# Batches 4 to 7 gathered stage by stage, and waits put between fours of indirect transfers

## The diff under test

Three edits, all in GpSimd's program. The gathers of batches 4, 5, 6 and 7 leave the run ahead of the stages, and batch b + 3 is gathered at the head of stage b, for b = 1 to 4. The table gathers from chunk 18 on wait, after chunks 19, 23, 27 and 31, until what was issued has landed. In the second span's scatters GpSimd waits, before chunks 12, 16, 20, 24 and 28, until all scatters of the span so far have landed.

```diff
             def place(i, chunks):
 
                 for c in chunks:
+                    if i and c % 4 == 0:
+                        pool.wait_ge(S["scattered_1"], 16 * (c - FIRST))
                     if c % QC == 0:
                         pool.wait_ge(S["pos_ok"], c // QC + 1)
...
             place(0, range(FIRST))
-            fetch(range(FIRST + 10, NC))
+            for c in range(FIRST + 10, NC):
+                fetch((c,))
+                if c % 4 == 3:
+                    pool.wait_ge(e_got[c // QC], 16 * (c % QC + 1))
             nc.gpsimd.memset(xa[:], 1.0).then_inc(S["xa_set"], 1)
...
-            for b in range(2, B):
-                bring(1, b)
+            bring(1, 2)
+            bring(1, 3)
             n = 0
...
             for b in range(-2, B + 1):
+                if 1 <= b and b + 3 < B:
+                    bring(1, b + 3)
                 if 2 <= b + 2 < B:
                     values(b + 2)
```

## The computation

```python
base_embeds = base_embeddings[token_ids]               # (8, 512, 64)
rule_matrices = rule_transform[token_rules[token_ids]] # one of 100 matrices 64x64
h = einsum('bsd,bsde->bse', base_embeds, rule_matrices)
h = h + attn(layernorm(h))                             # 8 heads, rank 32, softmax over 512 keys
h = h + ffn(layernorm(h))                              # top 2 of 8 experts, hidden 128
```

## The kernel as it stood

| | |
|---|---|
| time, median of 3 runs | 663.07 us (662.15 to 665.81) |
| profiled execution | 663.97 us, span 662.2 us |
| mean granted TensorE clock | 0.898 |
| busy share of the span | TensorE 80%, VectorE 63%, ScalarE 43%, GpSimd 35% |
| L517, table gathers | 32, mean 995 ns |
| L525, scatters | 32, mean 1020 ns |
| L533, row gathers | 32, mean 959 ns |
| loads of `e_in` by GpSimd, issue to landing | 3.3 us, median |

### Profiler output for the unedited kernel

How to read it: one execution, slowest core, us unless ns; L and a number is a source line. 1 busy time by engine, 2 the same in 40 slices (tenths; PEclk the granted TensorE clock), 3 DMA queues, 4 the chain that set the end, 5 groups by cost and what they waited for, 6 DMA issues and landing times.

```text
span 662.2 us, 9427 instructions
## 1 busy us (share of the span) xinstructions
PE 526.7 (80%) x2732; PEld 291.5 (44%) x2732; DVE 419.1 (63%) x1018; ACT 288.0 (43%) x566; POOL 230.6 (35%) x379
## 2 busy tenths in 40 slices
PE   0173903697879379699999999999999899999684
PEld 0043801255644133344544554454454455666462
DVE  5621686563115166588868886896975866764566
ACT  0101401035554144445565556556555445466333
POOL 5674057623225710040134133223322413454422
PEclk9995965569799569799999999999999989999968
DMA  8732513813472106252422142044043100000000
GB/s 245 266 88 50 129 35 78 195 39 95 97 207 41 26 7 151 54 124 58 97 51 48 42 92 69 1 97 104 2 97 79 27 1 10 1 11 8 2 8 9
DMA packets 21935, 47.05 MB, mean 71 GB/s; under 512 B 6264, under 2 KB 11720, under 8 KB 21824
## 3 DMA queue, kind: packets, MB, share of 16 engines
q1 hardware_dynamic: 15552, 32.23, 20.5%
q0 software_dynamic: 4752, 8.20, 4.9%
q10 hardware_dynamic: 1584, 6.03, 2.8%
HBM read 9.97 MB, written 11.01 MB: 32 GB/s over the span
## 4 chain that ended last, share of the span: by engine, by line
PE 55%; DVE 18%; issue 9%; DMA 5%; another core or an unknown queue 4%; ACT 4%; POOL 3%; SPq 2%; DVEq 0%; ACTq 0%; POOLq 0%
PE bank L1217 13%; PE bank L1203 10%; PE bank L1183 6%; PE bank L1075 5%; PE bank L1145 4%; DVE mx L952 4%; PE bank L1167 4%; PE bank L1139 2%; PE bank L1140 2%; DVE r_sb L999 2%; POOL r_sb L586 1%; DMA front<-in_weights 1%; PE bank L1228 1%; POOL ctxT L517 1%
## 5 line engine op out<-in xcount | busy, mean ns | idle before, releaser
L952 DVE TENSOR_REDUCE mx<-bank 128x1 f32<-128x512 f32 x256 | 171.5, 687 | 111.1 <-PE bank L1203 84.4
L586 POOL TENSOR_TENSOR r_sb<-r_sb 128x256 f32<-128x256 f32 x180 | 93.9, 521 | 280.4 <-DVE r_sb L1017 176.6
L643 ACT ACTIVATE prob<-bank 128x512 f32<-128x512 f32 x256 | 139.0, 596 | 74.7 <-PE bank L1183 43.8
L1203 PE MATMUL bank<-ks,qs 96*128 96x512 f32 x256 | 124.7, 491 | 25.6 <-DVE mx L952 12.4
L1217 PE MATMUL bank<-prob,xa 128*64 128x512 f32 x448 | 125.3, 638 | 2.8 <-issue 2.8
L1203 PEld LDWEIGHTS bank<-ks,qs 96*128 96x128 f32 x256 | 51.4, 201 | 144.3 <-issue 122.9
L1183 PE MATMUL bank<-qs,ks 97*128 97x512 f32 x224 | 79.0, 435 | 0.8 <-DMA qs<-negm 0.8
L701 ACT ACTIVATE r_sb<-bank,stay 128x512 f32<-128x512 f32 x56 | 37.1, 687 | 44.9 <-PE bank L1140 44.6
L1075 PE MATMUL bank<-r_sb,eT 128*64 128x64 f32 (+1 forms) x544 | 44.4, 242 | 12.3 <-ACT eT L626 8.3
L1075 PEld LDWEIGHTS bank<-r_sb,eT 128*64 128x64 f32 x544 | 39.4, 154 | 19.6 <-issue 10.6
L1183 PEld LDWEIGHTS bank<-qs,ks 97*128 97x128 f32 x224 | 39.1, 196 | 16.8 <-issue 10.8
(11 more groups left out here) (159 smaller groups left out, 700.7 us busy)
## 6 DMA issues: line engine op xcount, KB each, us to landing
qs<-qk_h SPq DMA_DIRECT2D x64, 128.0 KB
ks<-qk_h SPq DMA_DIRECT2D x56, 128.0 KB
qs<-qk_l SPq DMA_DIRECT2D x32, 128.0 KB
ks<-qk_l SPq DMA_DIRECT2D x28, 128.0 KB
emb_sorted<-front ACTq DMA_DIRECT2D x4, 608.0 KB
y_sorted<-y_out POOLq DMA_DIRECT2D x19, 128.0 KB, 2.4
e_in<-emb_sorted POOLq DMA_DIRECT2D x9, 256.0 KB, 3.3
emb_sorted<-front ACTq DMA_DIRECT2D x3, 640.0 KB
```

The source lines that it names most:

```text
L586: nc.gpsimd.tensor_tensor(a[:, at:at + width], src[:, 0:width], src[:, width:2 * width], ALU.add).then_inc(S["pool_chain"], 1)
L643: nc.scalar.activation(prob[:, step % NPROB, u % 2, :], bank[u % NST][:], ACT.Exp, scale=SC).then_inc(S["exp_done"], 1)
L952: V.tensor_reduce(mx[:, u // 16, u % 16:u % 16 + 1], bank[3 + n % 2][:], AX.X, ALU.max).then_inc(S["mx_done"], 1)
L1203: M(bank[3 + n % 2][:], qs[0:96, nb % 2, h, tt * 128:(tt + 1) * 128], ks[0:96, nb % 2, h, :], start=True, stop=True).then_inc(S["s_ps"], 1)
```

## Measured

The kernel took 642.04 us (median of 4 runs, 638.14 to 643.48) against 664.44 us for the kernel before (median of 4 runs, 662.15 to 669.08; the forecast counted from its first three, 663.07 us). The profiled execution has a span of 641.7 us and a mean granted clock of 0.922.

The account below looks back on a forecast made before the run. The prediction took the kernel to be bound by no engine where the change acts, with unknown-queue waits inside GpSimd's unbroken indirect transfers. Its terms, -11 - 4 + 5 + 2 = -8, gave 663.07 to 655 us, likely range 643 to 664 us.

Parts of the forecast that it names:

- The stall of stage 0 goes, worth 11 us: Row gathers ahead of the stages: with batches 4 to 7 gathered later, the 11.13 us wait goes nearly whole; 11 us gained.
- The front gains 4 us: Front stage: table gathers awaited in fours pause the run three times; of waits of 3.96 and 7.72 us, 4 gained.
- The waits among the scatters lose 5 us: Second span's scatters: five added waits take 9 to 15 us on GpSimd and delay the first load; 5 us lost.
- the forecast's own slack: First load of the second span: about 6 us of its delay were taken as slack before TensorE needs it.
- The gathers moved to stages 1 to 4 lose 2 us: Heads of stages 1 to 4: 16 gathers cost mostly idle GpSimd 5 us each stage, may hold up a fetch; 2 us lost.
- the forecast's case for a slower kernel: Scatter waits over 3 us each, four small runs stalling engines 5 us apiece: 9 + 20 paid, 15 gained, 675 us; slower 0.12.
- a fetch of instructions behind GpSimd's descriptors: Unknown-queue waits of 3.96, 7.72 and 11.13 us: an instruction fetch, or another small transfer, stands behind indirect descriptors until they pause.

## Review

### Why the direction was right and the size was wrong

**The main cause.** While GpSimd issues indirect transfers one after another for long, with 0.3 us between them, ScalarE and VectorE go on late although their inputs are complete, and TensorE, which waits for them, falls to the lower clock. In the kernel before, the run of 24 row gathers (203.94 to 233.80 us) kept VectorE waiting until 234.25 us and ScalarE until 236.35 us, 10 and 15 us after their inputs. Cutting the run ends it, wherever the transfers then stand. With nothing changed but a break of 2.1 to 2.4 us, filled with GpSimd's own work, after every four of the 24 row gathers the kernel took 644.11 us (before 662.12); with each four awaited, 645.15 us (before 665.69); with 16 of them moved to later stages, 648.74 us (before 665.69). The whole change took 642.04 us (before 664.44). Two further kernels kept the run of 24 whole (one with only the table gathers awaited, one with only the scatters), and both kept the stall: VectorE waited 10.50 us in the one and up to 8.41 us in the other, and went on 2.8 and 3.5 us after the last gather was issued.

**The stall of stage 0 goes, worth 11 us: right that it goes, its size too small by 5 to 6 us.** This is the largest miss. The forecast took the one piece of 11.13 us that the chain of waits put down to an unknown queue. The stretch from the first row gather of batch 2 to the first fold shrank by 16.1 us (77.92 to 61.86), and the moved gathers alone made the kernel 17 us faster. The term left out two things that the trace before shows. The stall has an earlier part: ScalarE waited 4.38 us until 217.42 us and VectorE 2.73 us until 217.46 us, while GpSimd issued the 8th to the 11th gather. And after each part TensorE ran at the lower level (1.2 GHz, granted clock 0.56 between 214 and 236 us and 0.63 between 235 and 247 us, against 1.00 between 200 and 222 us of the kernel after): four matmuls of probabilities and values took 1.97 us at 218.16 us and 1.98 us at 239.34 us, and 1.08 us at full clock.

**The front gains 4 us: about right, on the low side.** The awaited table gathers alone brought 0.96% (0.58 to 1.34%), which is 6.4 us (3.9 to 8.9). In the trace of the whole change the time from the first scatter to the first row gather went from 57.2 us (30.85 to 88.05) to 52.3 us (32.63 to 84.90). The first row gather came at 84.90 and 81.49 us in the two kernels with awaited table gathers, and between 88.05 and 89.11 us in the five without. The reading behind the step needs a correction: the forecast put all the unknown pieces inside the unbroken runs, but the one of 7.72 us ended at 61.99 us, 3.0 us after the last table gather had been issued (58.97 us), and the chain has a third piece of 2.10 us at 51.40 us.

**The waits among the scatters lose 5 us: wrong.** With them alone the kernel took 666.39 us against 665.69, ratio 1.002 (0.9979 to 1.0061). The forecast had them delay the first load of the second span by 9 to 15 us, of which 6 us were slack. Counted from the first row gather, that load came at 48.23 us instead of 40.42 with the whole change, 7.8 us later: each wait added 1.1 to 3.4 us, and the last one, there before as well, fell from 3.25 to 1.46 us. By the forecast's own slack 2 us were left to lose, and TensorE's transposes of the loaded rows came 1.7 us later on that count (51.46 against 49.79 us). What was missed besides is that the waits speed up what runs ahead of them. In the kernel before the scores slow down while the last scatters are issued (from 122 to 129 us one matmul every 1.4 us, where the kernel after has two in 1.64 us), so that ScalarE's first negated maxima, which its first exponentials wait for, come late:

```profile
136.66 0.27 ACT L712 ACTIVATE negm<-bank 16x128 fp32r<-16x128 f32 x1 [27.47 <-PE bank L1158]
```

and in the kernel after:

```profile
129.45 0.27 ACT L719 ACTIVATE negm<-bank 16x128 fp32r<-16x128 f32 x1 [23.75 <-PE bank L1165]
```

Counted from the first row gather that is 48.61 us before and 44.55 us after. With only the scatters awaited it is 44.26 us, and in the five kernels that scatter without a break 47.33 to 52.32 us, so it is the waits that bring it forward. Load and maxima then meet with no loss that can be measured. The forecast asked only for the slack of the loads and not for the speed of the other chain that meets them.

**The gathers moved to stages 1 to 4 lose 2 us: wrong, they lose nothing.** From the first fold to the end it took 380.3 us before, 379.8 us after, and 380.2 us with the moved gathers alone. GpSimd had room for them (between 281.86 and 500 us of the kernel before it was busy for 58.8 of 218.1 us), and none of the moved runs of four was followed by a "remote" wait (a release that the profile puts on no engine) of ScalarE or VectorE. Even the eight gathers of batches 2 and 3, without a break, left ScalarE only one wait of 2.28 us when the other 16 were moved.

**What the stall is made of: not shown.** The forecast read it as a fetch of instructions behind GpSimd's descriptors. No record bears that out: between 204 and 236 us the trace before has no packet of an instruction queue. The next one lies at 238.0 to 238.5 us, after VectorE had gone on (234.25 us), and it follows TensorE's transposes of batch 2 (235.65 us) as it does in the kernel after (packet at 217.5 to 218.0 us, transposes at 216.69 us). The Trainium skill, in "Runtime: NRT & Kernel Launch", section on instruction fetch mechanics, says that instructions are refilled in blocks of 16 KiB by a DMA queue of their own. This trace agrees on the size for one of its two instruction queues (25 packets, 0.41 MB; the other moved 22 packets of about 8 KB), and by that rule a late refill should have left such a packet at the stall's end. Nor were the DMA engines full: their busy share was 0.13 between 214 and 236 us of the kernel before. The Trainium skill's "DMA: Bandwidth & Descriptors", section on queues, rings and completion order, has each DMA engine take turns between its queues packet by packet; at that share the rule gives another queue's packet no reason to wait for 10 us, though no run here shows the turns themselves. What is shown is that breaks in the issuing remove the stall, with no wait for the data. Whether it is the break or the lower rate of transfers, and which notice or fetch comes late, stays open, since the profile names no releaser.

**The sum.** The three parts alone are 0.974, 0.9904 and 1.002. Their product is 0.967, and the whole is 0.9642: they add up within the intervals. The forecast of 655 us had -11 - 4 + 5 + 2; by these ratios of 664.44 us it is -17.3 (the stall and the moved gathers together, forecast as -9) - 6.4 + 1.3. In the forecast's case for a slower kernel the terms it gives, 9 and 20 us paid against 15 gained, come to 677 us, not to its 675.

### What to carry to other kernels

Where several engines stop at once with complete inputs and go on when GpSimd's run of indirect transfers ends, break the run: a pause of 2 us after every four cost nothing here and brought 18 us. GpSimd need not idle in it; here it filled a buffer that nobody reads, so work that it has anyway is worth a try. No change of the order was needed: with all gathers in place and awaited in fours the gain, 3.2% (2.5 to 3.8), is not to be told from the 3.6% of the whole change. Count with such a stall the half-clock matmuls behind it. Before a delay is charged to the total, look at what else the delayed work waits for, and whether the change speeds that up.

### What the runs showed of the hardware that was not expected

- In a run of 24 indirect gathers, 1.25 us apart, ScalarE once waited for 16.2 us and VectorE for 11.2 us, 15 and 10 us of it with complete inputs, although the DMA engines were busy for only 0.13 of the time. Breaks after every four removed it, be GpSimd busy with its own work in the break (2.1 to 2.4 us) or idle (1.6 to 3.5 us).
- The waits were longer the longer the run had lasted: ScalarE waited 1.8 and 2.3 us at the end of a run of eight, 4.4 us at the 8th to 11th gather of the run of 24, and from its 14th on until after the run's end.
- The waits for landing differ by what else moves: the fours of scatters kept GpSimd idle for 1.44 to 1.46 us, and for 3.6 to 3.7 us where the copies of queries and keys ran beside them.
